# Expert stage of a macaron layer: the transposes of the block two steps ahead go behind the first products, and the split of the rows behind the split of the hidden values

## The chip, the core and the metric

The kernel runs on one core of a Trainium2 chip. The metric is the device time of one execution in microseconds (us). Before the change the median of three executions was 1489.0 us (1487.72 to 1489.44).

The engines are named as the profile names them: PE is the matrix engine (PEld its weight loads), DVE the vector engine, ACT the scalar engine, POOL the gpsimd engine, SP the sync engine, which issues most of the DMA. A "q" behind an engine's name means its sequencer, the part that reads the instruction stream and handles register and control instructions itself.

## The reference, cut to what matters

```python
x = x + 0.5 * ffn(layernorm(x))          # 8 x 1024 tokens, 256 wide
x = x + attn(layernorm(x))               # Fourier attention with a running sum
x = x + 0.5 * ffn(layernorm(x))          # the same weights again

def ffn(x):                              # per token
    shared = (silu(x @ sw1) * (x @ sw3)) @ sw2
    s = sigmoid(x @ router_w.T)          # 8 experts
    idx = top_k(s + router_bias, 2)
    gates = s[idx] / s[idx].sum()
    h = gelu(x @ ew1[e])                 # 256 -> 256, exact gelu
    y = h @ ew2[e]                       # 256 -> 256
    return shared + sum over the two chosen experts of gates * y
```

The change is in the stage that computes `h` and `y` for the chosen experts. It runs twice, once for each `ffn` (called layer 0 and layer 1 here).

## The kernel before, in words

The kernel is written engine by engine: each engine has its own program, the order of its instructions is the order of the code, and the engines meet through semaphores. There is no scheduler. The functions called `phase_b` are the expert stage, one for each engine.

An earlier stage has written each token's normalised row into a list of its expert in device memory. The expert stage goes over 71 blocks (`PAIRS`) of 256 rows; a table in on-chip memory says for each block where it begins in the lists and whose expert it is. Step s of the stage works on several blocks at once:

- SP (line 369) loads the rows of a block into one of four slots of `b_xb`. It first waits for `s_goal` of the block four places ahead of it, which DVE signals at line 1428.
- PE transposes block s+2 (line 975, four instructions, into a bank of PSUM), then makes the first products of block s (lines 785 to 787 with `b_xbth`, `b_xbtl`, `b_w1h`, `b_w1l`: 12 instructions), then the second products of block s-2 (the same lines with `ew_h`, `ew_l`, `b_hth`, `b_htl`: 12 more). Each number is split into a high part, which the matrix engine reads exactly, and a low part that is the rest, so each product is three: high by high, high by low, low by high.
- ACT copies the high part of the transposed rows of block s+2 out of PSUM (`rows_high`, tile `b_xbth`), copies the high part of the expert's first weights (`weight_high`, `b_w1h`), applies the gelu to the first products of block s (line 673, `b_hb`) and copies its high part (`b_hth`). `weight_high` and `weight_low` read the expert's number from the table into a register: a TENSOR_LOAD and a few register instructions (lines 657 and 1406), all done by the sequencer.
- DVE makes the low part of the rows of s+2 (`rows_low`, `b_xbtl`), copies the low part of the weights (`weight_low`, line 1408, `b_w1l`), makes the low part of the hidden values of block s (`b_htl`), copies the second products of block s-2 out of PSUM (line 1426, `b_yb`) and the row numbers of block s+2 (line 1428, `b_goal`).
- POOL writes the rows of `b_yb` to device memory by those numbers (line 476).

From step 19 on each step of DVE also has a "tile": the results of 128 tokens are back from device memory (`b_yt`, one load per step by SP, line 387) and are added to the tokens with their gates, in two instructions at line 1438. The second of them waits for the first (a semaphore that DVE counts for itself; `ch.settle`, line 106). Layer 0 has 48 tiles in this stage (steps 19 to 66), layer 1 has 64 (steps 19 to 82, the last without blocks). In layer 1 ACT also adds a shift to one tile per step (line 686), and SP writes finished tokens out.

The steps are emitted by `run_steps`: some are written out one by one, and the middle ones are a loop on the chip. On DVE the steps -2 to 23 are written out, steps 24 to 59 are the loop (three turns of 12 steps), and the rest are written out again. In the loop, addresses and the values that are waited for are worked out by register instructions, which stand between the others in the stream.

The waits that matter: the first products of block s+2 need `b_xbtl` of that block (`s_bl`); the second products of block s need `b_htl` (`s_hl`); `rows_low` needs `rows_high` (`s_bh`), `b_htl` needs `b_hth` (`s_hh`).

Of the kernel before, what the change touches and what calls it, by code (L numbers as in the profile page):

```python
# [45 lines left out]
PAIRS = (TOPK * TOKENS + E * (BR - 1)) // BR  # L46
# [80 lines left out]
def inside(c, n):  # L127
    return not isinstance(c, int) or 0 <= c < n
# [8 lines left out]
def build(nc, x, wq, wk, wv, rw, rb, sw1, sw3, sw2, ew1, ew2, c_main, c_fwd, c_inv, c_tok, c_fill, c_sign, out):  # L137
    ctx = ExitStack()
    with ctx:
# [402 lines left out]
        def _(act):  # L542
            def copy(o, i):
                return act.activation(o, i, ACT.Copy)  # L544
# [102 lines left out]
            def phase_b(layer):  # L647
                p0 = PAIRS * layer

                def rows_high(s, u):  # L650
                    act.wait_ge(s_bps, s + (p0 + 3))
                    atleast(act, s_mm1, s + (p0 - 1))
                    copy(XBT["h"][:, (u + 2) % 4].rearrange("p k b t -> p (k b t)"),
                         bank[:, 1 - u % 2, :]).then_inc(s_bh, 1)

                def weight_high(s, u):
                    e = act.value_load(table[0:1, bass.ds(s + (PAIRS + 2), 1)], min_val=0, max_val=E - 1)
                    atleast(act, s_mm1, s + p0)
                    copy(W1["h"][:, (u + 2) % 3].rearrange("p (k n) -> p k n", k=KD), EW["h"][:, bass.ds(e, 1), :, 0, :]
                         .rearrange("p a k n -> p (a k) n")).then_inc(s_w1h, 1)  # L660

                def step(s, u, q):
                    par = u % 2
                    if isinstance(s, int) and s < 0:
                        weight_high(s, u)
                        rows_high(s, u)
                    elif inside(s + 2, PAIRS):
                        rows_high(s, u)
                        weight_high(s, u)
                    if inside(s, PAIRS):  # L670
                        act.wait_ge(s_mm1, s + (p0 + 1))
                        atleast(act, s_hl, s + (p0 - 1))
                        act.activation(HB[:, par], bank[:, 2 + par, :], ACT.Gelu).then_inc(s_gelu, 1)
                        act.wait_ge(s_gelu, s + (p0 + 1))
                        atleast(act, s_yps, s + (p0 - 3))
                        copy(HT["h"][:, u % 4].rearrange("p m t -> p (m t)"), HB[:, par]).then_inc(s_hh, 1)
                    if layer == 0 and isinstance(s, int) and s == PAIRS - 2:
                        act.wait_ge(s_rstd, CH + 1)
                        act.wait_ge(s_bps, PAIRS - 1)
                        act.wait_ge(s_goal, PAIRS - 1)  # L680
                        normalised(0, 0, XN_FIRST[0])
                    if layer and inside(s - SHIFT, TILES):
                        if isinstance(s, int) and s == SHIFT:
                            act.wait_ge(s_xout, 4 * CH)
                        xt = X[:, bass.ds(s - SHIFT, 1), :].rearrange("p a d -> p (a d)")
                        act.activation(xt, xt, ACT.Identity,
                                       bias=shift_a[:, bass.ds(s - SHIFT, 1)]).then_inc(s_full, 1)

                act.wait_ge(s_ehi, CH)
                act.wait_ge(s_table, layer + 1)  # L690
                act.wait_ge(s_hps, M * CH * (layer + 1))
                act.wait_ge(s_dhalf, layer + 1)
                run_steps(act, step, -2, 12, PAIRS - 11, TILES + SHIFT if layer else PAIRS, 12)
# [88 lines left out]
        def _(pe):  # L782
# [170 lines left out]
            def phase_b(layer):  # L953
                p0 = PAIRS * layer

                def load_expert(s, par):
                    pe.reg_load(offset[par], table[0:1, bass.ds(s + PAIRS, 1)])

                def weights_at(par):
                    return pe.snap(offset[par], min_val=0, max_val=E - 1)  # L960

                def second(h, e, m):
                    return EW[h][:, bass.ds(e, 1), m, 1, :].rearrange("p a n -> p (a n)")

                def step(s, u, q):
                    par = u % 2
                    if inside(s + 2, PAIRS):
                        slot = (u + 2) % 4
                        pe.wait_ge(s_xb[slot], (q * 3 + (u + 2) // 4) * 16 + (YW[slot] // 2 * layer + 16))
                        atleast(pe, s_bl, s + (p0 + 1))  # L970
                        if isinstance(s, int) and s == -1:
                            pe.wait_ge(s_xout, 2 * CH * (layer + 1))
                        for k in range(KD):
                            for blk in range(2):
                                ins = pe.transpose(bank[:, 1 - par, (2 * k + blk) * P:(2 * k + blk + 1) * P],  # L975
                                                   XB[:, slot, blk, k * P:(k + 1) * P], ident)
                        ins.then_inc(s_bps, 1)
                    if inside(s - 2, PAIRS):
                        before = weights_at(par)
                    if inside(s, PAIRS):  # L980
                        pe.wait_ge(s_bl, s + (p0 + 1))
                        pe.wait_ge(s_w1h, s + (p0 + 1))
                        pe.wait_ge(s_w1l, s + (p0 + 1))
                        atleast(pe, s_gelu, s + (p0 - 1))
                        for m in range(KD):
                            for k in range(KD):
                                ins = three(bank[:, 2 + par, m * BR:(m + 1) * BR],
                                            lambda h: W1[h][:, u % 3, k * HR + m * P:k * HR + (m + 1) * P],
                                            lambda h: XBT[h][:, u % 4, k].rearrange("p b t -> p (b t)"),
                                            k == 0, k == KD - 1)  # L990
                        ins.then_inc(s_mm1, 1)
                    if inside(s - 1, PAIRS):
                        load_expert(s - 1, 1 - par)
                    if inside(s - 2, PAIRS):
                        pe.wait_ge(s_hl, s + (p0 - 1))
                        atleast(pe, s_yok, s + (p0 - 3))
                        for blk in range(2):
                            for m in range(KD):
                                ins = three(bank[:, 6 + par, blk * D:(blk + 1) * D],
                                            lambda h: HT[h][:, (u + 2) % 4, m, blk * P:(blk + 1) * P],  # L1000
                                            lambda h: second(h, before, m), m == 0, m == KD - 1)
                        ins.then_inc(s_yps, 1)
                    if layer == 0 and isinstance(s, int) and s == PAIRS - 1:
                        pe.wait_ge(s_mat, 64)
                        attention_weights(1)
                        pe.wait_ge(s_gelu, PAIRS)
                        attention_weights(0)
                    if layer == 0 and isinstance(s, int) and s == PAIRS:
                        pe.wait_ge(s_txn, 1)
                        transposed(XN_FIRST[0])  # L1010
                    if layer == 0 and isinstance(s, int) and s == PAIRS + 1:
                        pe.wait_ge(s_yok, PAIRS)
                        attention_weights(2)

                pe.wait_ge(s_table, layer + 1)
                offset = [pe.alloc_register(f"expert_{layer}_{par}") for par in range(2)]
                run_steps(pe, step, -2, 12, PAIRS - 11, PAIRS + 2, 12)
# [86 lines left out]
        def _(dve):  # L1104
# [286 lines left out]
            def phase_b(layer):  # L1391
# [19 lines left out]
                def step(s, u, q):  # L1411
                    par, slot = u % 2, (u + 2) % 4
                    if isinstance(s, int) and s < 0:
                        weight_low(s, u)
                        rows_low(s, u)
                    elif inside(s + 2, PAIRS):
                        rows_low(s, u)
                        weight_low(s, u)
                    if inside(s, PAIRS):
                        dve.wait_ge(s_hh, s + (p0 + 1))  # L1420
                        low(HT["l"][:, u % 4].rearrange("p m t -> p (m t)"), HB[:, par],
                            HT["h"][:, u % 4].rearrange("p m t -> p (m t)")).then_inc(s_hl, 1)
                    if inside(s - 2, PAIRS):
                        dve.wait_ge(s_yps, s + (p0 - 1))
                        atleast(dve, s_ysc[slot], (q * 3 + ((u + 2) // 4 - 1)) * 32 + YW[slot] * layer)
# [159 lines left out]
```

## Time and profile before

| what | value |
|---|---|
| median of the runs | 1489.0 us |
| the profiled execution | 1490.91 us |
| its span, from the first to the last instruction | 1489.1 us |
| granted clock of PE over the span | 0.974 of full speed |
| PE busy | 94% of the span |
| DVE busy | 80% |
| ACT busy | 66% |
| POOL busy | 56% |
| expert stage, transposes of layer 0 | 336.5 to 565.2 us |
| expert stage, transposes of layer 1 | 1222.9 to 1456.0 us |

The busy shares are averages over four different stages, so what a change in one stage is worth is read from that stage. The page's chain of work that ended last is at PE for 62% of the span, at DVE for 13% and at DVE's sequencer for 4%. Tiles are named as in the program, with a letter ahead for the stage (`b_` is the expert stage). Matrix instructions overlap, so a row that says 0.28 us can be followed by the next one 0.12 us later.

### The profile page before, as it was taken

The page shows a single profiled execution, that of the slowest core. Times are in us where ns is not written, and L with a number is a line of the kernel's source. Part 1 is how long each engine was busy: PE and PEld are TensorE (multiplying, and loading weights), DVE is VectorE, ACT ScalarE, POOL GpSimd, SP SyncE. Part 2 cuts the span into 40 slices and gives each one's busy share as a digit, 9 for nine tenths or more (in the row PEclk, how much of TensorE's full clock was granted, in tenths as well). Part 3 has the DMA queues.
Part 4 walks back from the last instruction along what each step waited for, and adds up shares of the span by engine and source line. Part 5 has one row for each costly group of instructions (what it writes and reads, how often), then busy time and mean ns, then how long its engine had stood idle before and what let it go on. Part 6 is the DMA issues. An engine that isn't in the chain of part 4 may idle for free.

```text
span 1489.1 us, 34374 instructions
## 1 busy us (share of the span) xinstructions
PE 1399.1 (94%) x9592; PEld 1278.8 (86%) x9593; DVE 1190.8 (80%) x3312; ACT 983.5 (66%) x1481; POOL 839.7 (56%) x958
## 2 busy tenths in 40 slices
PE   5999999999999998899998977999999989999994
PEld 4888888889999998799987866888888879999994
DVE  5778888767799996678899876777777666799997
ACT  4556665547777774888887774555555548888782
POOL 2555555544776766444489533555555435766664
PEclk9999999999999999999999988999999989999997
DMA  4223333245687783100001010111111144688897
GB/s 142 91 100 105 105 104 108 80 139 154 189 238 233 228 239 108 36 1 1 0 28 56 5 38 30 56 55 54 54 58 58 53 145 144 205 269 259 270 278 237
DMA packets 108956, 177.01 MB, mean 119 GB/s; under 512 B 14528, under 2 KB 73800, under 8 KB 108488
## 3 DMA queue, kind: packets, MB, share of 16 engines
q1 hardware_dynamic: 82952, 104.16, 25.1%
q0 software_dynamic: 25920, 71.86, 13.0%
q8 instruction: 37, 0.61, 0.2%
q14 instruction: 47, 0.39, 0.1%
HBM read 95.75 MB, written 86.70 MB: 123 GB/s over the span
## 4 chain that ended last, share of the span: by engine, by line
PE 62%; DVE 13%; issue 8%; POOL 4%; DVEq 4%; DMA 2%; ACT 2%; SPq 1%; ACTq 0%; POOLq 0%
PE bank L785 16%; PE bank L786 16%; PE bank L787 16%; DVE b_yb L1426 3%; PE bank L1082 3%; DVEq L1406 2%; DVE X L1438 2%; PE bank L975 2%; PE bank L810 2%; PE bank L1063 2%; POOL results L476 1%; PE bank L1065 1%; POOL t_yg L531 1%; DVE b_htl L1109 1%; DVE b_xbtl L1109 1%
## 5 line engine op out<-in xcount | busy, mean ns | idle before, releaser
L476 POOL DMA_INDIRECT results<-b_yb,b_goal x284 | 333.1, 1173 | 186.5 <-issue 108.5
L463 POOL DMA_INDIRECT lists<-a_rows,a_slots x256 | 263.1, 1028 | 217.7 <-issue 134.5
L544 ACT ACTIVATE a_uh<-a_gate_u 128x512 fp32r<-128x512 f32 x124 | 74.5, 624 | 179.5 <-PE bank L787 166.2
L785 PE MATMUL bank<-b_xbth,b_w1h 128*128 128x256 f32 x568 | 172.7, 304 | 0.0
L787 PE MATMUL bank<-b_xbth,b_w1l 128*128 128x256 f32 x568 | 161.7, 285 | 0.0
L786 PE MATMUL bank<-b_xbtl,b_w1h 128*128 128x256 f32 x568 | 161.3, 284 | 0.0
L786 PE MATMUL bank<-ew_l,b_hth 128*128 x568 | 161.0, 283 | 0.0
L787 PE MATMUL bank<-ew_h,b_htl 128*128 x568 | 160.8, 283 | 0.0
L785 PE MATMUL bank<-ew_h,b_hth 128*128 x568 | 160.2, 282 | 0.0
L785 PE MATMUL bank<-a_sw2h,a_uh 128*128 128x256 f32 x496 | 142.5, 287 | 0.0
L786 PE MATMUL bank<-a_sw2l,a_uh 128*128 128x256 f32 x496 | 140.1, 283 | 0.0
L787 PE MATMUL bank<-a_sw2h,a_ul 128*128 128x256 f32 x496 | 140.0, 282 | 0.0
L1109 DVE TENSOR_TENSOR b_htl<-b_hb,b_hth 128x512 fp32r<-128x512 f32 x142 | 97.5, 687 | 44.2 <-ACT b_hth L544 44.2
L544 ACT ACTIVATE b_xbth<-bank 128x512 fp32r<-128x512 f32 x142 | 84.8, 597 | 72.2 <-PE bank L975 69.7
L785 PE MATMUL bank<-t_wfh,t_xah 128*128 128x256 f32 x384 | 114.1, 297 | 8.3 <-DVE t_xal L1109 7.5
L1438 DVE SCALAR_TENSOR_TENSOR X<-b_yt,gates,X 128x256 f32 (+1 forms) x224 | 107.1, 480 | 17.9 <-DMA b_yt<-results 6.0
L786 PE MATMUL bank<-t_wfl,t_xah 128*128 128x256 f32 x384 | 109.9, 286 | 0.0
L785 PEld LDWEIGHTS bank<-b_xbth,b_w1h 128*128 128x128 f32 x568 | 109.5, 193 | 0.0
L786 PEld LDWEIGHTS bank<-b_xbtl,b_w1h 128*128 128x128 f32 x568 | 109.4, 193 | 0.0
L544 ACT ACTIVATE b_w1h<-ew_h 128x512 fp32r x142 | 89.7, 632 | 29.3 <-issue 17.0
L787 PEld LDWEIGHTS bank<-b_xbth,b_w1l 128*128 128x128 f32 x568 | 108.8, 192 | 0.0
L785 PEld LDWEIGHTS bank<-ew_h,b_hth 128*128 128x128 f32 x568 | 108.3, 191 | 0.3 <-issue 0.2
(226 smaller groups left out, 4537.5 us busy)
## 6 DMA issues: line engine op xcount, KB each, us to landing
b_xb<-lists SPq DMA_DIRECT2D x142, 264.0 KB
b_yt<-results SPq DMA_DIRECT2D x112, 256.0 KB
X<-in_L_attn_x SPq DMA_DIRECT2D x16, 512.0 KB, 4.3
out<-X SPq DMA_DIRECT2D x16, 512.0 KB
lists<-in_c_fill SPq DMA_DIRECT2D x24, 264.0 KB, 3.9
results<-b_yb,b_goal POOLq DMA_INDIRECT x284
w_raw_ew<-in_L_ffn_ew SPq DMA_DIRECT2D x32, 128.0 KB, 2.3
lists<-a_rows,a_slots POOLq DMA_INDIRECT x256, 2.4
```

What stands on the lines that cost most here:

```text
L463: pool.indirect_dma_start(out=lists, out_offset=bass.IndirectOffsetOnAxis(ap=slots[:, q, k, j:j + 1], axis=0), in_=rows[:, 0 if k and last ...
L476: pool.indirect_dma_start(out=results, out_offset=bass.IndirectOffsetOnAxis(ap=goal[:, u, blk:blk + 1], axis=0), in_=YB[:, u % 4, blk, :], ...
L544: return act.activation(o, i, ACT.Copy)
L785: pe.matmul(o, a("h"), b("h"), start=first, stop=False)
L786: pe.matmul(o, a("h"), b("l"), start=False, stop=False)
L787: return pe.matmul(o, a("l"), b("h"), start=False, stop=last)
L810: ins = pe.transpose(bank[:, k, j * P:(j + 1) * P], rows[:, par, j, k * P:(k + 1) * P], ident)
L975: ins = pe.transpose(bank[:, 1 - par, (2 * k + blk) * P:(2 * k + blk + 1) * P], XB[:, slot, blk, k * P:(k + 1) * P], ident)
L1082: ins = pe.matmul(bank[:, to + half_, i * D:(i + 1) * D], VT[:, r, j * P:(j + 1) * P], WI[:, r, :], start=(r == 0), stop=(r == 1))
L1109: return dve.tensor_tensor(o, v, h.bitcast(F32), ALU.subtract)
L1426: dve.tensor_copy(YB[:, slot].rearrange("p b d -> p (b d)"), bank[:, 6 + par, :]).then_inc(s_yok, 1)
L1438: ins = dve.scalar_tensor_tensor(xt, YT[slot][:, k * D:(k + 1) * D], gates[:, k, bass.ds(t, 1)], xt, ALU.mult, ALU.add)
```

## The change

On PE the four transposes of block s+2 move from the head of step s to behind the first products of block s (only the two steps ahead of the first block keep them at the head). On ACT `rows_high` moves from the head of the step to its end, behind the copy of `b_hth`; the weights come first. On DVE `rows_low` moves behind `b_htl`, and `weight_low` comes first. No instruction is added or dropped.

```diff
@@ ACT, phase_b, step
                         weight_high(s, u)
                         rows_high(s, u)
                     elif inside(s + 2, PAIRS):
-                        rows_high(s, u)
                         weight_high(s, u)
                     if inside(s, PAIRS):
                         act.wait_ge(s_mm1, s + (p0 + 1))
...
                         copy(HT["h"][:, u % 4].rearrange("p m t -> p (m t)"), HB[:, par]).then_inc(s_hh, 1)
+                        if inside(s + 2, PAIRS):
+                            rows_high(s, u)
@@ PE, phase_b, step
                     par = u % 2
-                    if inside(s + 2, PAIRS):
+
+                    def transposes():
                         slot = (u + 2) % 4
                         pe.wait_ge(s_xb[slot], (q * 3 + (u + 2) // 4) * 16 + (YW[slot] // 2 * layer + 16))
                         atleast(pe, s_bl, s + (p0 + 1))
...
                         ins.then_inc(s_bps, 1)
+
+                    if isinstance(s, int) and s < 0:
+                        transposes()
                     if inside(s - 2, PAIRS):
                         before = weights_at(par)
...
                         ins.then_inc(s_mm1, 1)
+                        if inside(s + 2, PAIRS):
+                            transposes()
                     if inside(s - 1, PAIRS):
                         load_expert(s - 1, 1 - par)
@@ DVE, phase_b, step
                     elif inside(s + 2, PAIRS):
-                        rows_low(s, u)
                         weight_low(s, u)
                     if inside(s, PAIRS):
                         dve.wait_ge(s_hh, s + (p0 + 1))
                         low(HT["l"][:, u % 4].rearrange("p m t -> p (m t)"), HB[:, par],
                             HT["h"][:, u % 4].rearrange("p m t -> p (m t)")).then_inc(s_hl, 1)
+                        if inside(s + 2, PAIRS):
+                            rows_low(s, u)
```

What this does to the streams is shown at two places. In the new file the lines below the first edit have other numbers: 1109 becomes 1116, 1406 becomes 1413, 1408 becomes 1415, 1438 becomes 1446, 975 becomes 977, and 785 to 787 become 786 to 788.

The first place is DVE in the loop of layer 0, from the wait between the two instructions of a tile to the copy of `b_yb` in the next step. ISA and REGISTER_ALU are register instructions of the sequencer; L106 is the value for the wait on the first of the two. Before:

```order
L106 REGISTER_ALU
L1438 ISA
L1438 SCALAR_TENSOR_TENSOR X<-b_yt_109,gates,X 128x256
L1401 REGISTER_ALU
L1109 TENSOR_TENSOR b_xbtl<-bank,b_xbth 128x512
L1406 ISA
L1406 TENSOR_LOAD table
L1406 ISA x2
L1408 ISA
L1408 COPY b_w1l<-ew_l 128x512
L1109 TENSOR_TENSOR b_htl<-b_hb,b_hth 128x512
L1426 COPY b_yb<-bank 128x512
```

After:

```order
L106 REGISTER_ALU
L1446 ISA
L1446 SCALAR_TENSOR_TENSOR X<-b_yt_109,gates,X 128x256
L1413 ISA
L1413 TENSOR_LOAD table
L1413 ISA x2
L1415 ISA
L1415 COPY b_w1l<-ew_l 128x512
L1116 TENSOR_TENSOR b_htl<-b_hb,b_hth 128x512
L1408 REGISTER_ALU
L1116 TENSOR_TENSOR b_xbtl<-bank,b_xbth 128x512
L1434 COPY b_yb<-bank 128x512
```

The subtraction for `b_xbtl`, which stood between the tile and the read of the table, now stands behind `b_htl`; between the tile's second instruction and the copy of `b_w1l` there are now register instructions alone.

The second place is PE in the same loop, around the transposes of one step. Before:

```order
L785 MATMUL bank<-ew_h,b_hth 128x256
L786 MATMUL bank<-ew_l,b_hth 128x256
L787 MATMUL bank<-ew_h,b_htl 128x256
L134 REGISTER_ALU
L975 MATMUL bank<-cst,b_xb 128x128 x4
L134 REGISTER_ALU
L785 MATMUL bank<-b_xbth,b_w1h 128x256
L786 MATMUL bank<-b_xbtl,b_w1h 128x256
L787 MATMUL bank<-b_xbth,b_w1l 128x256
```

After:

```order
L786 MATMUL bank<-b_xbth,b_w1h 128x256
L787 MATMUL bank<-b_xbtl,b_w1h 128x256
L788 MATMUL bank<-b_xbth,b_w1l 128x256
L977 MATMUL bank<-cst,b_xb 128x128 x4
L958 ISA
L958 TENSOR_LOAD table
L134 REGISTER_ALU
L786 ISA
L786 MATMUL bank<-ew_h,b_hth 128x256
```

The four transposes have gone from between the second products of one step and the first products of the next to between the first and the second products of the same step.

## Rows read from the trace of the kernel before

**Rows 1.** DVE's two loops: us, busy (x) of PE, PEld, DVE, ACT, POOL, PEclk, DMA.

```profile
420.80:543.70 122.90, 122.39 (x1026) 120.96 (x1025) 115.04 (x253) 88.89 (x146) 86.23 (x72) 1.00 0.80 231
1308.60:1433.40 124.80, 121.00 (x1013) 119.54 (x1012) 115.12 (x252) 102.54 (x183) 83.60 (x72) 1.00 0.87 266
```

**Rows 2.** The loops' b_htl instructions: duration ns min/median/max, first and last start, forms.

```profile
L1109 DVE TENSOR_TENSOR b_htl<-b_hb,b_hth x37: 671/683/753, 420.8 to 543.7; 128x512 fp32r<-128x512 f32 x37
L1109 DVE TENSOR_TENSOR b_htl<-b_hb,b_hth x37: 671/684/744, 1308.6 to 1433.4; 128x512 fp32r<-128x512 f32 x37
```

**Rows 3.** Line 975 in the same steps, and PE's waits there (total, times, longest).

```profile
L975 PE MATMUL bank<-cst,b_xb x145: 270/272/328, 417.4 to 538.3; 128*128 128x128 f32 x145
L975 PE MATMUL bank<-cst,b_xb x145: 270/272/325, 1304.4 to 1428.9; 128*128 128x128 f32 x145
PE bank L975 <- DMA b_xb<-lists: 3.8, 7, 1.1
```

**Rows 4.** Timeline of DVE, one step of the loop: start, us, instruction.

```profile
427.28 0.43 DVE L1408 CAST b_w1l<-ew_l 128x512 fp32r x1
427.62 0.68 DVE L1109 TENSOR_TENSOR b_htl<-b_hb,b_hth 128x512 fp32r<-128x512 f32 x1
428.22 0.68 DVE L1426 COPY b_yb<-bank 128x512 f32<-128x512 f32 x1
428.82 0.28 DVE L1428 CAST b_goal<-b_xb 128x2 int32<-128x2 f32 x1
428.89 1.10 DVE L1438 SCALAR_TENSOR_TENSOR X<-b_yt,gates,X 128x256 f32 x2
429.91 0.68 DVE L1109 TENSOR_TENSOR b_xbtl<-bank,b_xbth 128x512 fp32r<-128x512 f32 x1
```

**Rows 5.** Timeline of DVE, a step written out, with a tile.

```profile
548.18 1.00 DVE L1438 SCALAR_TENSOR_TENSOR X<-b_yt,gates,X 128x256 f32<-128x256 f32 x2
...
549.70 0.54 DVE L1408 CAST b_w1l<-ew_l 128x512 fp32r x1
550.16 0.67 DVE L1109 TENSOR_TENSOR b_htl<-b_hb,b_hth 128x512 fp32r<-128x512 f32 x1
...
551.42 0.99 DVE L1438 SCALAR_TENSOR_TENSOR X<-b_yt,gates,X 128x256 f32<-128x256 f32 x2
```

**Rows 6.** Timeline of DVE, no tile: start, us, instruction, [idle before <- releaser].

```profile
400.88 0.69 DVE L1109 TENSOR_TENSOR b_htl<-b_hb,b_hth 128x512 fp32r<-128x512 f32 x1 [0.91 <-ACT b_hth L544]
```

**Rows 7.** The chain of waits in the loop, the same step: start us, us, what.

```profile
429.40 0.06 DVEq L1438
...
429.51 0.06 DVE X L1438
...
429.73 0.49 DVEq L1406
...
430.66 0.43 DVE b_w1l L1408
```

**Rows 8.** Line 1406's TENSOR_LOAD: loop of layer 0, of layer 1, and written-out steps.

```profile
L1406 DVEq TENSOR_LOAD <-table x36: 301/396/648, 423.0 to 542.6; - x36
L1406 DVEq TENSOR_LOAD <-table x36: 300/500/694, 1310.8 to 1432.1; - x36
L1406 DVEq TENSOR_LOAD <-table x7: 299/304/314, 545.6 to 564.9; - x7
```

**Rows 9.** Timeline of PE in the loop: transposes, first products, the next transposes.

```profile
423.99 0.60 PE L975 MATMUL bank<-cst,b_xb 128*128 128x128 f32 x4
...
424.34 0.36 PE L785 MATMUL bank<-b_xbth,b_w1h 128*128 128x256 f32 x1
...
427.29 0.60 PE L975 MATMUL bank<-cst,b_xb 128*128 128x128 f32 x4
```

**Rows 10.** Timeline at the stage's begin: the first b_htl, the third block's first products.

```profile
344.20 0.69 DVE L1109 TENSOR_TENSOR b_htl<-b_hb,b_hth 128x512 fp32r<-128x512 f32 x1 [2.08 <-ACT b_hth L544]
344.94 0.36 PE L785 MATMUL bank<-b_xbth,b_w1h 128*128 128x256 f32 x1
```

## The prediction

> **What bounds the kernel now.** The page gives PE as the bound of the whole, so I looked next at the waits of PE in the expert stage, then at the stretches of that stage, and last at DVE step by step. In the order of the rows:
>
> DVE has almost no idle time in the loop, steps 24 to 59, where every step has a tile: it is busy 115.0 of 122.9 us in layer 0 and 115.1 of 124.8 in layer 1 [rows 1]. Its 36 steps take 122.9 and 124.8 us, 3.41 and 3.47 each [rows 2]. PE at full rate needs 3.30 (423.99 to 427.29) [rows 9]. So DVE, not PE, is the slower engine there, by 0.1 us per step, and falls behind: `b_htl` of step 24 starts 420.8 - 417.4 = 3.4 us after the transposes of its step, that of step 60 543.7 - 538.3 = 5.4 us [rows 2, 3]. PE's 36 steps take 120.9 and 124.5 us [rows 3] instead of 36 x 3.30 = 118.8; the excess is 2.1 and 5.7 us, and the part that PE shows as a wait for the rows' load is 3.8 us in layer 1 [rows 3]. That is all that a better place for the transposes can win, about 8 us.
>
> Where a step has no tile, DVE is not late: `b_htl` waits 0.91 us for ACT [rows 6]. There nothing that is moved costs anything.
>
> One step of DVE in the loop, by the starts [rows 4]: `b_htl` to `b_yb` 0.60, to `b_goal` 0.60, to the tile 0.07, the tile to `b_xbtl` 1.02; `b_xbtl` is an instruction of `b_htl`'s size (0.60 to the next), and the weight copy takes 0.46 when nothing holds it up (549.70 to 550.16) [rows 5]. Sum 3.35. The chain shows what stands beside it. The sequencer is held between the two instructions of the tile (its register instruction for the second runs at 429.40, after the first has ended), the second starts at 429.51, the read of the table begins at 429.73, lasts 0.49, and 0.44 us of register work later, at 430.66, the copy of the weights starts [rows 7]. Meanwhile DVE works on `b_xbtl` from 429.91 [rows 4], which covers all but 0.15 us of it.
>
> **The change, part by part.**
>
> *DVE.* `b_xbtl` goes behind `b_htl`. It costs the same 0.60 there, but the table read has lost its cover: what is now queued behind the second tile instruction is the read and, behind it, everything else of the step. From the start of the second tile instruction to the weight copy it takes 0.12 + T + 0.44, where T is the read; the 0.22 us ahead of the read in rows 7 holds two register instructions, of which the one for `b_xbtl` goes, so I take half. T is 0.30 to 0.65 in layer 0's loop (median 0.40) and 0.30 to 0.69 in layer 1's (median 0.50) [rows 8]. The step then is: `b_goal` to tile 0.07, first to second tile instruction 0.62 (1.10 less a second instruction of 0.48 [rows 4]), 0.56 + T, copy to `b_htl` 0.34 (a copy that had to wait is through sooner [rows 4]), and three times 0.60. That is 3.39 + T: 3.79 in layer 0, 3.89 in layer 1. The old steps took 0.06 and 0.12 more than 3.35, about half of it because the read stuck out; I keep 0.03 and 0.06: 3.82 and 3.95 us.
>
> *What PE then does.* The first products of block s+2 need `b_xbtl` of that block, now made 0.60 + 0.68 us after the start of `b_htl` of step s. PE at full rate comes there 6.6 us after the first products of step s, so `b_htl` may start up to 5.3 us after them before PE waits. It starts 3.4 - 0.35 = 3.0 us after them when the loop of layer 0 begins and 4.2 - 0.35 = 3.8 in layer 1 (0.35 is the way from the transposes to the first products [rows 9]); so 2.3 and 1.5 us are absorbed, after four steps or so, and from then on PE runs at DVE's pace.
> Layer 0: 36 x 3.82 - 2.3 = 135.2, against 120.9: +14.3.
> Layer 1: 36 x 3.95 - 1.5 = 140.7, against 124.5: +16.2.
> Both loops end with DVE 5.3 us behind instead of 5.0 and 4.1, and what ends the stage (the last tiles, the statistics for the next stage) is DVE's: +1.5 together.
>
> *PE.* The same instructions in another order. The transposes no longer stand at the head, so a load may land 1.4 us later (12 products at 0.12) without a wait; the longest wait, 1.1 us [rows 3], would go, and with it the excess of 2.1 and 5.7 us. It is inside the differences above, since the old lengths hold it: PE no longer waits for the load but for `b_xbtl`. The loads themselves hang on `b_goal`, which comes 0.60 us later in DVE's step; with steps of 3.8 us that doesn't bind.
>
> *ACT.* Busy 88.9 and 102.5 us over the loops, 2.5 and 2.8 us a step [rows 1], below 3.8. Its own table read follows the copy of the rows as before. It costs nothing as long as DVE's step is the longer one.
>
> *The start of the stage.* The first products of the third block now wait for `b_xbtl` behind the first `b_htl`. That one starts at 344.20 [rows 10], so its rows would be ready at 345.5; at 344.94 PE begins these products [rows 10]. Against that the first products come sooner, as one block of transposes less stands ahead of them. Between 0 and 1 us per layer; I take 0.5, so +1.0.
>
> *Sum.* 14.3 + 16.2 + 1.5 + 1.0 = 33.0 us on the profiled execution's 1490.9, 1523.9. That execution is 1.9 above the median of the runs, so I forecast 1522.0 (+2.2%).
>
> *Bounds.* With T at 0.30 the steps are 3.72 and 3.75, the layers +10.7 and +9.0, with the ends 1.5 and no cost at the start +21: 1510. With T at 0.65 and 0.69, 4.07 and 4.14, +23.3 and +23.0, the ends and 2.0 at the start: +50, 1539. Below nothing the read can only cost if the sequencer hides it, which is the first rival.
>
> **A rule against this forecast.** In the loop the sequencer's register instruction for the second tile instruction runs only after the first has ended, and the read follows the start of the second by 0.22 us [rows 7]. The Trainium skill, Perfetto Trace Analysis, section "Per-instruction lifecycle", says that a DVE instruction is pushed into a wait queue and that the sequencer can take the next one before its semaphores are satisfied. By that rule alone the read would run beside the first tile instruction and be hidden. The same section lets an instruction of the sequencer itself wait in the sequencer, with nothing behind it read meanwhile; by that one the loop, where the wait is held by a register instruction, pays in full, and the trace's rows agree with it there. In the steps written out there are no such register instructions, and the first read of those, at 545.6 [rows 8], does not decide, since `b_xbtl` stands ahead of it.
>
> **The rivals.**
>
> *The read is hidden (not slower).* If the sequencer runs ahead in the loop too, DVE's step stays at 3.35 plus the same 0.03 and 0.06: 36 x 3.38 - 2.3 = 119.4 (against 120.9, -1.5) and 36 x 3.41 - 1.5 = 121.3 (against 124.5, -3.2); with the ends and the start, 2.5 more, it comes to 1487. For it: the rule above, and the steps written out, which need 3.24 (548.18 to 551.42 [rows 5]). Against it: rows 7. It decides at a step of 3.43 us (72 x 3.43 - 3.8 + 2.5 is the old 245.4): below that, the excess won back pays for all else. If DVE's ends cost nothing either, it is 1485.
>
> *All tiles pay, not the loop's alone.* If the written-out steps expose the read as well, 12 more steps in layer 0 and 16 in layer 1 take 3.24 + 0.5 instead of PE's 3.30: 28 x 0.44 = 12 more, 1534. For it: the code is the same there. Against it: without register instructions the second tile instruction can be left waiting while the read goes on, and T is 0.30 there [rows 8].
>
> *The load's wait alone goes.* If only PE counted, the 8 us of excess would go: 1481. Against it: the rows of `b_htl` show a DVE without slack [rows 1, 2].
>
> **How the numbers follow.** A difference of 0.2%, 3 us, is about what a measurement of this kernel can tell from none. Forecast (the loops pay) 0.70; all tiles pay 0.13; the read is hidden 0.13, of which 0.09 within 0.2% and 0.04 faster; the load's wait alone 0.04, faster. So slower 0.83, same 0.09, faster 0.08. The likeliest case's own range is 1510 to 1539. The range reaches down to 1498, for a read that is covered in part, and up to 1541; it leaves out the two faster cases and a little at the top, under 2 in 10.
>
> **What would show it.** In the new profile `b_htl` should come every 3.8 to 3.95 us in the loops, 137 and 142 us for 36 steps; the weight copy should have about 0.45 us of idle time before it in every loop step, with the issue named as what ended it, and hardly any in the steps written out; PE should wait at the first products for `b_xbtl`, 0.5 us a step, and no longer for the rows' load. The forecast is wrong if `b_htl` keeps coming every 3.4 us, if the idle time before the weight copy is below 0.2, or if PE's wait is at another place. A step right in kind with T off by 0.1 us moves the time by 7 us.

## The result, and the profile after

The changed kernel takes 1523.84 us (median of 4 runs, 1523.03 to 1529.35) against 1488.45 us for the kernel before (median of 4): a ratio of 1.0244, interval 1.0230 to 1.0257, so slower. The profiled execution took 1523.03 us with a span of 1521.2; that of before took 1490.91 with 1489.1. The difference of the spans is 32.1 us, and the question is where it stands.

The page after: engines, the row of the first products' weight loads (busy, mean ns, idle time before them), and the chain by engine.

```profile
PE 1416.4 (93%) x9592; PEld 1283.0 (84%) x9593; DVE 1187.9 (78%) x3312; ACT 958.6 (63%) x1481; POOL 812.6 (53%) x958
...
PE 65%; DVE 13%; issue 8%; DVEq 4%; DMA 2%; POOL 2%; ACT 1%; SPq 0%; POOLq 0%; ACTq 0%
...
L786 PEld LDWEIGHTS bank<-b_xbth,b_w1h 128*128 128x128 f32 x568 | 109.3, 192 | 36.9 <-DVE b_xbtl L1116 32.4
```

The page still says PE; only the last row points elsewhere: the weight loads of the first products stood idle for 36.9 us, 32.4 of it until DVE had made `b_xbtl`.

To see where the 32.1 us are, the span is cut at the same places in both kernels: at the first products of block 0, block 24, block 60 and the last block (70 in each layer), then again in layer 1. Windows of the kernel before (start:end, length, then busy time and count of PE, PEld, DVE, ACT, POOL, then PEclk, DMA share, GB/s):

```profile
339.95:417.72 77.77, 77.77 (x651) 77.77 (x649) 58.83 (x126) 59.02 (x97) 49.20 (x42) 0.98 0.61 177
417.72:538.68 120.96, 120.45 (x1011) 119.19 (x1010) 113.19 (x249) 87.63 (x144) 86.33 (x71) 1.00 0.80 232
538.68:571.35 32.67, 32.67 (x276) 32.33 (x274) 31.98 (x75) 23.36 (x38) 21.97 (x21) 1.00 0.75 226
571.35:1226.61 655.26, 613.06 (x3832) 544.81 (x3831) 506.94 (x1405) 427.61 (x555) 347.18 (x457) 0.96 0.13 43
1226.61:1304.79 78.18, 78.18 (x651) 78.18 (x649) 58.22 (x126) 65.18 (x113) 48.56 (x42) 0.98 0.59 175
1304.79:1429.29 124.50, 120.70 (x1012) 119.24 (x1010) 114.22 (x251) 101.50 (x181) 84.72 (x72) 1.00 0.87 267
1429.29:1461.99 32.70, 32.57 (x275) 32.32 (x274) 31.64 (x70) 26.78 (x49) 22.13 (x21) 1.00 0.90 275
1461.99:1489.10 27.11, 6.17 (x50) 5.76 (x48) 16.46 (x34) 2.45 (x6) 10.12 (x10) 0.70 0.73 233
```

The same stretches of the changed kernel:

```profile
338.05:416.76 78.71, 78.71 (x649) 78.71 (x649) 56.43 (x125) 55.68 (x98) 39.14 (x41) 0.97 0.60 173
416.76:551.52 134.76, 127.66 (x1011) 120.84 (x1009) 114.32 (x250) 81.49 (x146) 81.32 (x72) 1.00 0.74 210
551.52:589.01 37.49, 34.92 (x276) 33.18 (x276) 32.87 (x77) 20.87 (x38) 21.57 (x21) 1.00 0.67 204
589.01:1241.49 652.48, 610.88 (x3826) 544.16 (x3827) 504.65 (x1404) 426.67 (x553) 347.26 (x457) 0.97 0.13 43
1241.49:1320.01 78.52, 77.89 (x650) 77.66 (x649) 56.05 (x124) 61.35 (x114) 39.13 (x41) 0.99 0.60 173
1320.01:1455.07 135.06, 128.08 (x1011) 120.93 (x1009) 114.45 (x250) 95.69 (x182) 81.61 (x72) 1.00 0.82 244
1455.07:1492.40 37.33, 35.11 (x276) 33.28 (x277) 32.61 (x71) 25.51 (x49) 21.74 (x21) 1.00 0.83 247
1492.40:1521.20 28.80, 6.37 (x48) 5.90 (x48) 17.86 (x38) 2.03 (x4) 10.75 (x11) 0.69 0.71 229
```

| stretch, by the first products of the blocks | before | after | difference |
|---|---|---|---|
| up to block 24 of layer 0 | 417.72 | 416.76 | -1.0 |
| blocks 24 to 60, layer 0 (loop) | 120.96 | 134.76 | +13.8 |
| blocks 60 to 70, layer 0 (mostly written out) | 32.67 | 37.49 | +4.8 |
| block 70 of layer 0 to block 24 of layer 1 | 733.44 | 731.00 | -2.4 |
| blocks 24 to 60, layer 1 (loop) | 124.50 | 135.06 | +10.6 |
| blocks 60 to 70, layer 1 | 32.70 | 37.33 | +4.6 |
| behind block 70 | 27.11 | 28.80 | +1.7 |
| sum | 1489.1 | 1521.2 | +32.1 |

DVE's busy time in the loops hardly changed (113.2 to 114.3 in layer 0), its work is the same; what came to it is idle time. PE's granted clock was 1.00 of full speed (2.4 GHz) in all four tile stretches on both sides, so no clock effect is in the difference. The rows that answer to [rows 2], 37 `b_htl` in the loops after:

```profile
L1116 DVE TENSOR_TENSOR b_htl<-b_hb,b_hth x37: 672/684/687, 421.4 to 557.6; 128x512 fp32r<-128x512 f32 x37
...
L1116 DVE TENSOR_TENSOR b_htl<-b_hb,b_hth x37: 672/684/687, 1324.6 to 1461.4; 128x512 fp32r<-128x512 f32 x37
```

36 steps take 136.2 and 136.8 us, 3.78 and 3.80 each, where they took 3.41 and 3.47. One of these steps in DVE's timeline, which answers to [rows 4]:

```profile
435.82 0.43 DVE L1415 CAST b_w1l<-ew_l 128x512 fp32r x1 [0.36 <-PE bank L788]
436.16 0.68 DVE L1116 TENSOR_TENSOR b_htl<-b_hb,b_hth 128x512 fp32r<-128x512 f32 x1
436.76 0.69 DVE L1116 TENSOR_TENSOR b_xbtl<-bank,b_xbth 128x512 fp32r<-128x512 f32 x1
437.37 0.68 DVE L1434 COPY b_yb<-bank 128x512 f32<-128x512 f32 x1
437.96 0.16 DVE L1436 CAST b_goal<-b_xb 128x2 int32<-128x2 f32 x1
438.03 1.11 DVE L1446 SCALAR_TENSOR_TENSOR X<-b_yt,gates,X 128x256 f32 x2
```

Every instruction starts about 0.6 us after the one before it or sooner; only the weight copy has idle time ahead of it, 0.36 us. The label puts that down to PE's bank. The chain of the same step (start us, us, what) says what really ran, and answers to [rows 7]:

```profile
434.97 0.08 DVE X L1446
...
435.09 0.30 DVEq L1413
...
435.42 0.19 DVEq L1413
...
435.82 0.10 DVE b_w1l L1415
```

The second tile instruction starts at 434.97, the read of the table begins 0.12 us later, lasts 0.30, and the copy starts 0.43 after its end. Of DVE's own work only that tile instruction runs beside the read, until 435.46; then DVE is idle for the 0.36 us. Before the change `b_xbtl` stood there. The read in after: loop of layer 0, of layer 1, written-out steps of layer 0 [rows 8 before].

```profile
L1413 DVEq TENSOR_LOAD <-table x36: 300/312/486, 420.0 to 552.8; - x36
...
L1413 DVEq TENSOR_LOAD <-table x36: 301/314/454, 1323.3 to 1456.3; - x36
...
L1413 DVEq TENSOR_LOAD <-table x8: 304/318/635, 560.0 to 586.6; - x8
```

Its median fell from 0.40 and 0.50 to 0.31 and 0.31. And a step that is written out, with a tile, to be held against [rows 5] (the second row starts inside the first one's pair):

```profile
566.82 0.99 DVE L1446 SCALAR_TENSOR_TENSOR X<-b_yt,gates,X 128x256 f32<-128x256 f32 x2
...
567.33 0.48 DVE L1446 SCALAR_TENSOR_TENSOR X<-b_yt,gates,X 128x256 f32<-128x256 f32 x1
568.09 0.43 DVE L1415 CAST b_w1l<-ew_l 128x512 fp32r x1 [0.28 <-PE bank L788]
...
L1413 DVEq TENSOR_LOAD <-table x1: 317/317/317, 567.3 to 567.3; - x1
```

The read begins with the second tile instruction, not beside the first, and the copy stands idle for 0.28 us here too. The kernel before has the same start in its written-out steps:

```profile
548.70 0.48 DVE L1438 SCALAR_TENSOR_TENSOR X<-b_yt,gates,X 128x256 f32<-128x256 f32 x1
...
L1406 DVEq TENSOR_LOAD <-table x1: 300/300/300, 548.7 to 548.7; - x1
```

There `b_xbtl` starts at 549.10 and covers the rest, so the read cost nothing in that step. In both kernels all 23 written-out reads that stand behind a written-out tile begin 0.012 to 0.016 us after the start of its second instruction.

### The profile page after: what moved, and what is told of

The parts are those of the page before. It is cut to its first block, busy times and chain, and to the rows that moved or that the text cites. A ratio compares the mean times of both kernels' runs of the same rounds, so it can differ in the third digit from the quotient of the medians.

```text
span 1521.2 us, 34374 instructions
## 1 busy us (share of the span) xinstructions
PE 1416.4 (93%) x9592; PEld 1283.0 (84%) x9593; DVE 1187.9 (78%) x3312; ACT 958.6 (63%) x1481; POOL 812.6 (53%) x958
## 4 chain that ended last, share of the span: by engine, by line
PE 65%; DVE 13%; issue 8%; DVEq 4%; DMA 2%; POOL 2%; ACT 1%; SPq 0%; POOLq 0%; ACTq 0%
PE bank L786 17%; PE bank L787 16%; PE bank L788 16%; DVE b_xbtl L1116 4%; PE bank L1089 3%; DVE b_yb L1434 3%; DVE X L1446 3%; DVEq L1413 3%; PE bank L1070 2%; PE bank L811 2%; PE bank L977 2%; PE bank L1072 2%; DVE b_htl L1116 1%; POOL lists L463 1%; PE bank L1055 1%
## 5 line engine op out<-in xcount | busy, mean ns | idle before, releaser
L476 POOL DMA_INDIRECT results<-b_yb,b_goal x284 | 305.4, 1075 | 247.6 <-DVE b_yb L1434 199.3
L672 ACT ACTIVATE b_hb<-bank 128x512 f32<-128x512 f32 x142 | 84.8, 597 | 152.7 <-PE bank L788 151.4
L786 PE MATMUL bank<-ew_h,b_hth 128*128 x568 | 172.2, 303 | 0.5 <-DVE b_yb L1434 0.4
L786 PEld LDWEIGHTS bank<-b_xbth,b_w1h 128*128 128x128 f32 x568 | 109.3, 192 | 36.9 <-DVE b_xbtl L1116 32.4
L787 PEld LDWEIGHTS bank<-ew_l,b_hth 128*128 128x128 f32 x568 | 107.8, 190 | 0.1
```

Source lines behind the costliest of these rows:

```text
L476: pool.indirect_dma_start(out=results, out_offset=bass.IndirectOffsetOnAxis(ap=goal[:, u, blk:blk + 1], axis=0), in_=YB[:, u % 4, blk, :], ...
L786: pe.matmul(o, a("h"), b("h"), start=first, stop=False)
L787: pe.matmul(o, a("h"), b("l"), start=False, stop=False)
```

## The experiments

Theory A: DVE bounds the steps that have a tile; the table read, stripped of the instruction that covered it, makes DVE's step a third of a microsecond longer, and that is the whole loss. Theory B: the loss comes from the moved transposes of PE or from ACT's new order. A third, C, was that the better place of the transposes is worth some microseconds by itself once DVE is fast enough. In the diffs only the lines of the edit are shown. The windows below run, for each kernel, from the first products of block 24 to those of block 60 in layers 0 and 1, so their lengths stand against 120.96 and 124.50 (before) and 134.76 and 135.06 (changed).

**The changed kernel with DVE's old order.**

```diff
@@ DVE, phase_b, step (of the changed kernel)
                     elif inside(s + 2, PAIRS):
+                        rows_low(s, u)
                         weight_low(s, u)
...
-                        if inside(s + 2, PAIRS):
-                            rows_low(s, u)
```

> The changed kernel with VectorE's old order (b_xbtl at the head of the step, ahead of the weights' read); PE and ACT keep the new order. Theory A (the table's read has lost its cover on DVE): DVE's loop step falls back from 3.79 to 3.35-3.47 us, the idle time before the weight copy from 0.37 to under 0.15, and the kernel to 1485-1491 us. Rival B (the transposes and the ACT copy of the rows come too late, so that b_xbtl is late whatever DVE does): stays at 1515-1525 us, with PE waiting for b_xbtl 0.4 us a step.

Measured: 1493.88 us, 1.0027 times the kernel before (1.0014 to 1.0040). The loops, and PE's wait for the rows' load in layer 1's (total, times, longest):

```profile
417.98:539.23 121.25, 121.12 (x1010) 120.09 (x1009) 113.67 (x249) 81.34 (x146) 85.54 (x72) 1.00 0.80 234
1308.49:1432.78 124.29, 121.91 (x1011) 119.39 (x1010) 114.76 (x252) 95.68 (x182) 84.22 (x72) 1.00 0.88 267
...
PE bank L977 <- DMA b_xb<-lists: 2.0, 3, 1.0
```

The loops are back at their old lengths within 0.3 us: their loss hangs on DVE's order, and B falls. But the transposes' new place wins nothing there either: the load's wait in layer 1's loop falls from 3.8 us in 7 times [rows 3] to 2.0 in 3, and the loop stays as long, as DVE's old step bounds it. The median lies some 3 us above what A allowed, and the interval lies above 1, so the new order of PE and ACT costs some 0.3% by itself. The profiled execution, 5.7 us longer in span than that of before, has them outside the loops: 2.9 from block 70 of layer 0 to layer 1's first transposes, 1.3 in the two stretches from block 60 to 70 and 1.6 behind block 70 of layer 1. Why is not shown.

**The kernel before with DVE's new order alone.**

```diff
@@ DVE, phase_b, step (of the kernel before)
                     elif inside(s + 2, PAIRS):
-                        rows_low(s, u)
                         weight_low(s, u)
...
+                        if inside(s + 2, PAIRS):
+                            rows_low(s, u)
```

> The kernel before with only VectorE's order changed; PE and ACT as before. Theory A: the whole loss comes from this part alone: 1519-1527 us, loop step 3.7-3.95 us, 0.37 us idle before the weight copy. Rival B: 1486-1491 us, since the rows come as early as before.

Measured: 1528.82 us, 1.0278 (1.0260 to 1.0296).

The loops, then PE's waits in layer 0's loop and in layer 1's:

```profile
419.63:553.32 133.69, 126.32 (x1011) 119.34 (x1010) 113.97 (x250) 86.54 (x144) 79.93 (x72) 1.00 0.74 212
1323.64:1459.72 136.08, 123.29 (x1011) 119.29 (x1010) 115.16 (x250) 101.24 (x181) 82.29 (x72) 1.00 0.81 243
...
PE bank L975 <- DVE b_xbtl L1109: 7.1, 31, 0.7
...
PE bank L975 <- DMA b_xb<-lists: 11.0, 9, 2.0
```

DVE's part alone brings the whole loss, 2 us over A's upper end. The two loops together take 269.77 us, those of the changed kernel 269.82: with DVE as the bound PE's order hardly matters there (1.1 us less in layer 0, 1.0 more in layer 1). What differs is the name of the wait. Here PE waits at the transposes, in layer 0's loop for `b_xbtl`, in layer 1's mostly for the load; in the changed kernel at the first products, for `b_xbtl` (15.0 us in 39 times by the waits of the whole kernel). A reader of layer 1's waits alone would blame the load. The 5 us between the medians of the two kernels stand outside the loops: of the 4.5 us between the profiled spans 3.6 lie between a layer's first transposes and block 24's first products, which takes 82.6 and 83.0 us here and 81.1 and 80.9 in the changed kernel. No run here says why.

**The changed kernel with the read made early.** The number of the next expert is read behind the copy of `b_yb`, ahead of the tile, into a register of its own; `weight_low` only takes it from there.

```diff
@@ DVE, phase_b (of the changed kernel)
+                expert = dve.alloc_register(f"dve_expert_{layer}")
+                def read_expert(n):
+                    dve.reg_load(expert, table[0:1, bass.ds(n + PAIRS, 1)])
+                read_expert(0)
                 def weight_low(s, u):
-                    e = dve.value_load(table[0:1, bass.ds(s + (PAIRS + 2), 1)], min_val=0, max_val=E - 1)
+                    e = dve.snap(expert, min_val=0, max_val=E - 1)
...
+                    if inside(s + 3, PAIRS):
+                        read_expert(s + 3)
```

> The changed kernel in which VectorE's sequencer reads the expert's number for the next step's weight copy ahead of the copy of the row numbers (behind b_yb), into a register of its own; no instruction of the engine moves. Theory A: the read runs beside b_yb and the copy of the row numbers, the idle time before the weight copy falls under 0.1 us, the loop step to 3.3-3.4 us and the kernel to 1482-1490 us. Rival B: 1520-1525 us. A third reading (the copy is late for its wait on the first products, which the trace names at its idle time): also 1520-1525 us.

Measured: 1479.75 us, 0.9942 (0.9924 to 0.9959).

```profile
417.69:536.79 119.10, 119.10 (x1010) 119.10 (x1009) 113.38 (x253) 81.60 (x146) 74.56 (x73) 1.00 0.82 240
1299.20:1418.30 119.10, 119.10 (x1010) 119.10 (x1009) 113.39 (x253) 94.83 (x182) 74.25 (x73) 1.00 0.90 280
...
436.75 0.42 DVE L1422 CAST b_w1l<-ew_l 128x512 fp32r x1
437.15 0.69 DVE L1116 TENSOR_TENSOR b_htl<-b_hb,b_hth 128x512 fp32r<-128x512 f32 x1
```

Same order of DVE's instructions as in the changed kernel, but no idle time before the weight copy: the step is 3.31 us, and PE is busy for all of both loops. The whole loss is gone and 9.8 us more, 2 us below A's lower end. It also shows that the label "PE bank" before the copy was wrong: nothing about that bank was changed. A second measurement beside other kernels gave 1480.98 us, 0.9944 (0.9929 to 0.9959):

> The kernel of e4 once more (changed order, read early), beside e6 on the same chip: 1478-1482 us, 0.994 of the kernel before. Theory A: within 0.3% of e6. Rival C: 4 us or more faster than e6.

**The changed kernel with two reads.**

```diff
                 def weight_low(s, u):
+                    dve.value_load(table[0:1, bass.ds(s + (PAIRS + 2), 1)], min_val=0, max_val=E - 1)
                     e = dve.value_load(table[0:1, bass.ds(s + (PAIRS + 2), 1)], min_val=0, max_val=E - 1)
```

> The changed kernel with the read of the expert's number made twice on VectorE (the first result is not used). Theory A: each loop step grows by one more read with its register work, 0.31 + 0.33 = 0.64 us, in 72 loop steps and in some 15 written-out steps with a tile: +56 us, 1575-1585 us. Rival B: the second read disappears in DVE's slack, 1523-1530 us.

Measured: 1580.16 us, 1.0624 (1.0602 to 1.0647), 56.3 us over the changed kernel.

```profile
416.48:574.29 157.81, 128.49 (x1009) 121.04 (x1008) 114.28 (x253) 81.71 (x145) 78.75 (x72) 1.00 0.64 182
1348.54:1505.42 156.88, 128.50 (x1008) 121.06 (x1009) 114.27 (x253) 95.64 (x181) 78.92 (x72) 1.00 0.72 213
```

The loops grow by 23.1 and 21.8 us, 0.64 and 0.61 a step. That is the price of one read that nothing covers, measured by itself: 0.31 for the read, and the other 0.3 the register work behind it (the 0.43 us of the chain hold the copy's own address besides, which isn't doubled). From block 60 to 70, where most steps are written out, the two stretches grow by 5.6 and 4.8 us, so those steps pay for it too. It came out where A had it, and B falls.

**The kernel before with the read made early.** The same edit on the old order, everything else as before.

> The kernel before (old order on PE, ACT and DVE) with the expert's number read early on VectorE, behind b_yb, as in e4. Theory A (the read is the cost, the place of the transposes is worth little by itself): DVE's loop step 3.3-3.36 us, PE's excess of 2 and 5.7 us mostly gone, 1480-1484 us, within 0.3% of e4. Rival C (the transposes behind the first products are what wins once the read is out of the way): the rows' load is still waited for, 1485-1489 us, and e4 is 4 us or more faster.

Measured: 1483.18 us, 0.9953 (0.9939 to 0.9967).

```profile
417.01:536.11 119.10, 119.10 (x1012) 119.10 (x1010) 113.85 (x250) 87.79 (x144) 86.95 (x72) 1.00 0.80 237
1299.87:1421.94 122.07, 120.50 (x1012) 119.25 (x1009) 115.34 (x252) 100.29 (x181) 86.57 (x72) 1.00 0.89 272
```

So most of the gain needs no moved transposes. What they give beside it is 3.0 us in layer 1's loop, where by the waits PE stands for the load twice, 1.2 us in all; in the medians 1480.98 and 1483.18 lie 0.15% apart, and the intervals overlap. C's gain is in the rows but not above the measurement.

**Another way to hide the read.** Here the tile's two instructions are parted: the first goes behind `b_htl`, the second to the end of the step, so that the sequencer's wait between the two lies beside DVE's other work. Once in the changed kernel, with `weight_low` moved behind `rows_low`, and once on the kernel before. Only the place where the tile is parted is shown.

```diff
@@ DVE, phase_b, step_and_tile
-                    step(s, u, q)
-                    if inside(s - ADD, TILES if layer else EARLY * J):
-                        last_tile(s, u, q)
+                    tile = inside(s - ADD, TILES if layer else EARLY * J)
+                    step(s, u, q, (lambda: tile_half(s, u, q, 0)) if tile else None)
+                    if tile:
+                        tile_half(s, u, q, 1)
```

> The changed order with two more moves on VectorE: the weights' read and copy stand behind b_xbtl, and the two instructions of a tile are apart, the first behind b_htl, the second at the end of the step, so the second no longer waits for the first. Theory A: the sequencer is free when the read comes and b_xbtl covers it, DVE's loop step can be 3.25 us, PE sets 3.30: 1477-1483 us. Rival D (a covered read still costs when the engine's queue is full): 1485-1490 us.

> The kernel before with the two instructions of a tile apart (the first behind b_htl, the second at the end of the step), nothing else. Theory A: the old loop step of 3.41-3.47 us loses the 0.1 us between the two and the sequencer's wait, falls to 3.30-3.33, and most of PE's excess goes: 1480-1485 us. Rival C: PE still waits for the rows' load, 1486-1489 us.

Measured: 1484.38 us, 0.9960 (0.9946 to 0.9974), and 1481.26 us, 0.9948 (0.9933 to 0.9963). The loop of layer 1 in the first:

```profile
1303.32:1422.42 119.10, 119.10 (x1010) 119.10 (x1009) 111.26 (x253) 95.04 (x182) 85.17 (x73) 1.00 0.91 280
```

And in the second:

```profile
1299.22:1418.91 119.69, 119.62 (x1011) 119.16 (x1010) 111.72 (x253) 100.10 (x181) 74.30 (x73) 1.00 0.90 279
```

Both bring the loops to PE's rate, one of them without any change of PE's order. C falls for the second. The first lies 1.4 us above what A gave and 0.6 below D's range; its loops are as short as any, so D's cost is not in them, and it loses elsewhere. From block 70 of layer 0 to block 0 of layer 1, a stretch that holds almost none of the edited steps with a tile, the profiled executions of these kernels took from 650.9 and 651.3 us (the early read, twice) over 655.3 (the kernel before, and the first of these two) to 656.9 (DVE's old order): a spread as large as the differences between the four fast kernels, which these runs do not rank.

## Why the prediction came out as it did

The forecast was 1522.0 us, and the measured 1523.84 lies in its range. The mechanism held: DVE bounds the steps with a tile, the read loses its cover, PE falls to DVE's pace. But the sum is closer than its terms, since two of them were off in opposite directions and a third stands in the wrong place.

- *DVE's step in the loop, 3.39 + T.* Right in form. The chain has 0.12 + 0.30 + 0.43 from the second tile instruction to the copy, where the prediction had 0.12 + T + 0.44, and the experiment with two reads gives the same price again.
- *T itself.* Mis-sized. It was taken as the medians of before, 0.40 and 0.50 [rows 8], as if the read kept its length at its new place; it is 0.31 in both loops, and most steps are 3.69 us. Some are 3.96, in which the weight copy mostly lasts 0.55 to 0.67 instead of 0.43 us, and the first step of a turn of the loop takes 4.14 to 4.27; these bring the mean to 3.78 and 3.80, where 3.82 and 3.95 were forecast.
- *Layer 0's loop, predicted 135.2 (+14.3).* 134.76 (+13.8): near, with T too long, the slow steps not foreseen, and 1.4 us absorbed by PE's lead (136.2 less 134.76) instead of 2.3. The lead was to go from 3.0 to 5.3 us. It stood at 4.6 when the loop began (421.4 less 416.76), as the written-out steps with a tile ahead of the loop had already used 1.7 us of it, and went up to 6.0 to 6.7, as PE's two steps are longer then.
- *Layer 1's loop, predicted 140.7 (+16.2).* 135.06 (+10.6): 5.6 us too much. This is T: with 0.50 layer 1 was to be slower than layer 0, and it is not.
- *The written-out steps, predicted free.* Wrong: +4.8 and +4.6, 9.4 us from block 60 to 70. The rival that all tiles pay had 0.44 a step; measured is 0.47, over 20 steps, of which the loop still makes the first in each layer; ten of its 28 stand ahead of the loop, where they cost PE's lead. DVE's own written-out steps behind the loop take 3.67 us in the mean (3.46 to 3.86), where they took 3.25. So the rival was right here and the forecast was not. The forecast's reason was that without register instructions the second tile instruction could be left waiting while the read goes on. In the trace the read begins at 567.34, 0.01 us after the start of that instruction at 567.33. The prediction held that the reads of before do not decide this, as `b_xbtl` stands ahead of them; but the one at 548.7 begins 0.4 us before `b_xbtl` does and with the second tile instruction, so the kernel before showed it already. The rule of the Trainium skill, Perfetto Trace Analysis, section "Per-instruction lifecycle", that the sequencer takes the next instruction once one is in the wait queue, would have put the read beside the first tile instruction, 0.5 us earlier. For this read the trace does not agree with it, and the measurement decides.
- *The start of the stage, +0.5 each.* Not seen: from the first transposes to block 24's first products it takes 81.1 us in layer 0 in both kernels, and 80.9 instead of 81.9 in layer 1. The first 0.9 us of layer 0 were already there at the first transposes, ahead of anything that the change moves.
- *The ends, +1.5.* 1.7 us behind the last block, against 1.2 expected there, while the way from layer 0's last block to layer 1's first transposes (1239.1 after, 1222.9 before) is 1.4 us shorter; no run says why.
- *PE's wait changes its name.* As said: for `b_xbtl` at the first products, no longer for the load. The size, 0.5 us a step, reads smaller in the profile, as a waiting PE also shows in longer matmuls (busy 127.7 instead of 120.5 us in layer 0's loop).
- *The idle time before the weight copy, 0.45 us in the loop and hardly any in the written-out steps.* It is 0.37 in most loop steps and 0.26 to 0.65 in the written-out steps behind the loop, and the profile puts most of it down to PE's bank, not to the issue.
- *The read is hidden (the first rival).* Refuted. *The load's wait alone goes, 1481.* Refuted for this change; but its number is about what came out once DVE was freed of the read: 1479.75 and 1480.98.

Expected was 30.5 us in the loops, nothing in the written-out steps and 2.5 elsewhere; measured are 24.4, 9.4 and -1.7 (the table's first, fourth and last row). That the sum, 33.0 against 32.1, is right to 1 us is luck in that sense.

## What to carry to other kernels

Before an instruction of a busy engine is moved, look at what the sequencer does beside it: a scalar read from a table is free only where queued work of the engine covers the read and the register work behind it, here some 0.75 us. When an engine's step is a little longer than PE's, cut that step first (here an earlier read or a parted pair of instructions, each worth 0.4 to 0.6%); where PE's instructions stand then matters little. Judge a stretch by its length between the same two events, since the name of the wait changes with the order while the bound stays.

## What the runs showed of the hardware

*The sequencer and a waiting instruction.* In the written-out steps of the changed kernel nothing but an engine instruction that waits for its semaphore stood between the tile's first instruction and the read, and the read still began only when that instruction had started (567.33 and 567.34, and so in all 23), not before. Whether it is the sequencer that is held there or the read alone, the rows do not show.

*The read's length goes with its place.* In the kernel before, 54 of the 142 reads are longer than 0.35 us; in 51 of these a semaphore instruction of SP (line 257) ran within the read, and in 14 of the other 88. A longer read has more time for such a meeting, so the start is the fairer measure: where SP's instruction that waits for the tile's end came 0.27 to 0.30 us after the start of the read, 42 of 62 are long, and of the others 12 of 80. There SP then issues the load that the tile's end releases: the read runs from 429.73 to 430.22 [rows 7], SP's issue starts at 430.23. In the changed kernel the read is mostly through earlier, 435.09 to 435.39 with SP's issue at 435.69, and 30 of 142 are long, 13 of them without such an instruction within. This is a coincidence that was counted, not a cause that was tested. It may be why T was shorter at its new place; moving the read also moved it away from a neighbour.

*The length of the weight copy goes with POOL's writes.* In the changed kernel 98 weight copies had over 0.2 us of idle time ahead, and 28 of them are longer than 0.44 us. Each of the 28 began while POOL was in an indirect write (line 476), and ended 0.22 to 0.23 us after that write ended, as here (438.86 + 1.11 = 439.97, and the copy ends at 440.20):

```profile
438.86 1.11 POOL L476 DMA_INDIRECT results<-b_yb,b_goal  x1 [1.18 <-DVE b_yb L1434]
...
439.56 0.64 DVE L1415 CAST b_w1l<-ew_l 128x512 fp32r x1 [0.42 <-PE bank L788]
```

Of the 70 shorter ones 61 lie wholly within such a write, which ends at least 0.12 us after them. So the slow steps go with POOL; no run tests it.

*A label can be wrong.* The idle time before the weight copy was put down to PE's bank in the changed kernel, and it was the read: taking the read away took the idle time away.
